# Own rows loaded already transposed, multiplied unnormalised, and scaled in PSUM

**Profiler page.** One profiled execution on the slowest core, in us unless ns is written; L12 is line 12 of the kernel. 1 busy time (PEld: TensorE's weight loads), 2 busy tenths in 40 slices (PEclk: granted clock), 3 DMA queues, 4 the chain that ended last, 5 costly groups with the idle time before them and its releaser, 6 DMA issues.

```text
span 1357.0 us, 28623 instructions
## 1 busy us (share of the span) xinstructions
PE 1251.4 (92%) x6699; PEld 956.7 (71%) x6700; DVE 955.8 (70%) x3411; ACT 627.6 (46%) x1373; POOL 349.3 (26%) x336
## 2 busy tenths in 40 slices
PE   2299999999999999999999999999999999887557
PEld 2177777777777777777777777777777777665435
DVE  8677777777777777777777777777777777666433
ACT  2354454444444444444444444445555555454431
POOL 7521112211221122111221122212232222443420
PEclk9999999999999999999999999999999999988769
DMA  4322222222232222222222222222222222221100
GB/s 134 81 74 87 75 69 67 90 67 75 67 84 72 74 68 80 76 74 69 71 85 74 68 67 74 82 75 67 68 72 77 80 69 67 78 79 48 46 25 24
DMA packets 73029, 97.75 MB, mean 72 GB/s; under 512 B 29477, under 2 KB 39668, under 8 KB 72894
## 3 DMA queue, kind: packets, MB, share of 16 engines
q1 hardware_dynamic: 58120, 50.80, 13.6%
q0 software_dynamic: 14176, 45.64, 11.0%
q10 hardware_dynamic: 598, 0.07, 0.0%
HBM read 75.95 MB, written 20.60 MB: 71 GB/s over the span
## 4 chain that ended last, share of the span: by engine, by line
PE 87%; DVE 3%; POOL 3%; ACT 3%; issue 2%; DMA 2%; DVEq 0%; POOLq 0%; ACTq 0%
PE h_ps L749 19%; PE z_ps L667 10%; PE z_ps L668 10%; PE z_ps L669 10%; PE t_ps L690 7%; PE y_ps L667 6%; PE y_ps L668 5%; PE y_ps L669 5%; PE m_ps L679 4%; PE r_ps L743 3%; PE h_ps L759 3%; PE y_ps L722 2%; POOL wg_lo L443 1%; ACT msg_hi L565 1%; PE r_ps L767 1%
## 5 line engine op out<-in xcount | busy, mean ns | idle before, releaser
L479 POOL TENSOR_TENSOR msg_lo<-msg,msg_hi 128x512 f16<-128x512 f32 x116 | 133.9, 1156 | 874.0 <-ACT msg_hi L565 873.9
L449 POOL DMA_INDIRECT in_node<-in_x,edge x158 | 159.5, 1010 | 40.5 <-issue 35.9
L667 PE MATMUL y_ps<-w_hi,ht_hi 128*128 128x512 f32 x316 | 134.0, 424 | 0.0
L667 PE MATMUL z_ps<-wg_hi,xt_hi 128*128 128x512 f32 x316 | 132.8, 420 | 0.2 <-issue 0.2
L867 DVE BATCH_NORM_STATS2 stat_e<-in_node 128x6 f32<-128x512 f32 x174 | 111.9, 683 | 25.0 <-DMA in_node<-in_x,edge_further 15.3
L668 PE MATMUL z_ps<-wg_lo,xt_hi 128*128 128x512 f32 x316 | 125.8, 398 | 0.0
L667 PE MATMUL z_ps<-wg_hi,mt_hi 128*128 128x512 f32 x316 | 125.1, 396 | 0.5 <-issue 0.5
L668 PE MATMUL y_ps<-w_lo,ht_hi 128*128 128x512 f32 x316 | 125.5, 397 | 0.0
L669 PE MATMUL y_ps<-w_hi,ht_lo 128*128 128x512 f32 x316 | 125.2, 396 | 0.0
L669 PE MATMUL z_ps<-wg_hi,xt_lo 128*128 128x512 f32 x316 | 125.1, 396 | 0.0
L668 PE MATMUL z_ps<-wg_lo,mt_hi 128*128 128x512 f32 x316 | 124.8, 395 | 0.0
(11 more groups left out here) (153 smaller groups left out, 2712.6 us busy)
## 6 DMA issues: line engine op xcount, KB each, us to landing
x_in<-in_x SPq DMA_DIRECT2D x78, 256.0 KB, 2.6
out<-o_sb SPq DMA_DIRECT2D x78, 256.0 KB, 2.1
rdeg<-deg_rows SPq DMA_DIRECT2D x79, 64.5 KB, 2.9
in_node<-in_x,edge POOLq DMA_INDIRECT x158, 3.6
w_stage<-in_w_gnn SPq DMA_DIRECT2D x2, 1024.0 KB, 8.1
w_stage<-in_w SPq DMA_DIRECT2D x2, 1024.0 KB, 5.2
edge<-edge_list SPq DMA_DIRECT2D x79, 2.0 KB, 1.8
in_node<-in_x,edge_further POOLq DMA_INDIRECT x16, 3.5
```

What stands on the lines that cost most here:

```text
L449: pool.indirect_dma_start(out=raw[:, slot, a, :], out_offset=None, in_=x[:, :], in_offset=bass.IndirectOffsetOnAxis(ap=edges[:, a, 0:1], a ...
L479: pool.tensor_tensor(msg_lo[:, a, :], msg[:, a, :], msg_hi[:, a, :], op=ALU.subtract).then_inc(s_mlo, 1)
L667: nc.tensor.matmul(bank[:, :], hi[:, c, :], w_hi[:, w_from + c, :], start=start and c == 0, stop=False)
```

**Old kernel.**

| | before |
|---|---|
| median of 3 runs | 1357.91 us |
| profiled execution, its own time | 1358.59 us |
| span of its trace | 1357.0 us |
| mean granted TensorE clock | 0.974 |
| TensorE busy | 1251.4 us (92%) |
| VectorE busy | 955.8 us (70%) |
| ScalarE busy | 627.6 us (46%) |
| GpSimd busy | 349.3 us (26%) |
| chain that ended last, TensorE's share | 87% |
| edge items split (`msg_lo`) | 116, in 79 tiles |
| trips for items beyond the second | 8, two items each |
| waits of TensorE for `msg_lo` | 46.9 us, 16 times |
| waits of TensorE for `x2t_hi` before the router | 1.4 us, 2 times |

**Task.**

```python
def _layernorm(x, axis=-1, eps=1e-05):
    m = jnp.mean(x, axis=axis, keepdims=True)
    v = jnp.var(x, axis=axis, keepdims=True)
    return (x - m) / jnp.sqrt(v + eps)

def _L0_gnn_ref(x, w, edge_index):          # x (10000, 512) f32, w (512, 1024)
    msgs = x[src]
    summed = jax.ops.segment_sum(msgs, dst, num_segments=x.shape[0])
    deg = jax.ops.segment_sum(jnp.ones_like(dst, dtype=x.dtype), dst, num_segments=x.shape[0])
    neighbor_mean = summed / jnp.maximum(deg, 1.0)[:, None]
    message = jnp.concatenate([x, neighbor_mean], axis=-1)
    return jax.nn.relu(jnp.einsum('of,nf->no', w, message))

x = x + _L0_gnn_ref(_layernorm(x, axis=-1), L0_gnn_w, edge_index)
x = x + _L0_ffn_ref(_layernorm(x, axis=-1)[None], ...)[0]   # 8 experts of width 64, top 2
```

**Patch.** The host hands over a transposed copy of `x` besides `x` itself. Each tile's columns of it are loaded by DMA into `xt_in`, split into `xt_hi` and `xt_lo` straight from there, and multiplied without normalisation. So that the row mean drops out, the first half of the graph weights has its column mean taken off at the start: TensorE multiplies it by a matrix of ones, VectorE subtracts the result over 512. ScalarE then scales the own product in PSUM by 1/deviation of each row (the lane 0 of `scale`, which now has four slots), and the mean's product is added onto that. ScalarE's `xn`, and TensorE's four transposes of it in each tile, are gone.

```diff
+            def load_xt(k, c):
+                n = rows_of(k, c)
+                sync.dma_start(xt_in[:, c % 4, :, 0:n],
+                               xt[:, bass.ds(node_tile(k, c) * P, n)].rearrange("(a p) n -> p a n", p=P)
+                               ).then_inc(s_xt[c % 4], 16)
...
             for t in range(4):
                 load_x(0, t)
+            for t in range(4):
+                load_xt(0, t)
             sync.dma_start(w_stage[:, KC:2 * KC, :], wg_v[:, KC:2 * KC, :]).then_inc(s_wg[1], 16)
...
                         load_x(k, c + 4)
+                        wait_apart(sync, (s_xtlo, u + 1))
+                        load_xt(k, c + 4)
...
             for hi, c, at, s in chunks:
                 act.wait_ge(s, 16)
+                if hi is wg_hi and c < KC:
+                    act.wait_ge(s_wc, c + 1)
                 act.activation(hi[:, c, :], w_stage[:, at, :], ACT.Copy).then_inc(s_whi, 1)
...
                     act.activation(x2t_hi[:, :, :], t2_ps[:, :].rearrange("p (c n) -> p c n", c=KC), ACT.Copy).then_inc(s_x2hi, 1)
+                if nx1:
+                    act.wait_ge(s_zk, u + 2)
+                    act.activation(z_ps[(c + 1) % 2][:, :], z_ps[(c + 1) % 2][:, :], ACT.Copy,
+                                   scale=scale[:, (c + 1) % 4, 0:1]).then_inc(s_zs, 1)
                 if nx2:
-                    act.wait_ge(s_xt, v + 1)
-
-                    act.activation(xt_hi[:, :, :], t13_ps[:, :].rearrange("p (c n) -> p c n", c=KC), ACT.Copy).then_inc(s_xthi, 1)
+                    act.wait_ge(s_xt[(c + 2) % 4], 16 * (uses(k, c + 2, 4) + 1))
+                    act.activation(xt_hi[:, :, :], xt_in[:, (c + 2) % 4, :, :], ACT.Copy).then_inc(s_xthi, 1)
...
                     act.wait_ge(s_es, t * EDGE_STEPS + EDGE_STEPS)
-                    at_least(act, s_xt, w)
-                    act.activation(xn[:, :], x_in[:, (c + 3) % 4, :], ACT.Identity, bias=shift[:, 0:1],
-                                   scale=scale[:, 0:1]).then_inc(s_xn, 1)
...
+                    if b == 0 and c == c1:
+                        pe.wait_ge(s_wg[0], 16)
+                        pe.wait_ge(s_const, 11)
+                        for a in range(KC):
+                            last = nc.tensor.matmul(z_ps[0][:, :], ones[:, :], w_stage[:, a, :],
+                                                    start=a == 0, stop=a == KC - 1)
+                        last.then_inc(s_wmean, 1)
...
                     pe.wait_ge(s_mtlo, u + 1)
-                    product(z_ps[c % 2], mt_hi[:, c % 2, :, :], mt_lo[:, c % 2, :, :], wg_hi, wg_lo, KC, False, True).then_inc(s_z, 1)
+                    pe.wait_ge(s_zs, u + 1)
+                    product(z_ps[c % 2], mt_hi[:, c % 2, :, :], mt_lo[:, c % 2, :, :], wg_hi, wg_lo, KC, False, True, True).then_inc(s_z, 1)
...
-                    product(z_ps[(c + 1) % 2], xt_hi, xt_lo, wg_hi, wg_lo, 0, True, False)
+                    product(z_ps[(c + 1) % 2], xt_hi, xt_lo, wg_hi, wg_lo, 0, True, True).then_inc(s_zk, 1)
...
                 if nx2:
-                    pe.wait_ge(s_xn, v + 1)
-                    at_least(pe, s_htlo, u)
-                    at_least(pe, s_xtlo, v)
-                    transpose_rows(t13_ps, xn[:, :]).then_inc(s_xt, 1)
                     at_least(pe, s_mtlo, v)
                     sum_item(items_to(pe, further, v), 0, True)
...
             dve.memset(x_in[:, 0, :], 0.0).then_inc(s_zero, 1)
+            dve.memset(xt_in[:, 0, :, :], 0.0).then_inc(s_zero, 1)
...
+                if c0 == blocks[1][0]:
+                    dve.wait_ge(s_wmean, 1)
+                    for a in range(KC):
+                        dve.scalar_tensor_tensor(w_stage[:, a, :], z_ps[0][:, :], -1.0 / D, w_stage[:, a, :],
+                                                 op0=ALU.mult, op1=ALU.add).then_inc(s_wc, 1)
...
-                    dve.tensor_tensor(xt_lo[:, :, :], t13_ps[:, :].rearrange("p (c n) -> p c n", c=KC),
+                    dve.tensor_tensor(xt_lo[:, :, :], xt_in[:, (c + 2) % 4, :, :],
                                       f32(xt_hi[:, :, :]), op=ALU.subtract).then_inc(s_xtlo, 1)
```

More of the change, by code:

```diff
@@ L36, in uses, with moe_gnn_kernel @@
     return UNROLL // slots * k + c // slots
-def moe_gnn_kernel(nc, x, edges, dst, w_gnn, w_router, b_router, w1, b1, w2, b2, out):
+def moe_gnn_kernel(nc, x, xt, edges, dst, w_gnn, w_router, b_router, w1, b1, w2, b2, out):
     N, D = x.shape
@@ L137, in moe_gnn_kernel @@
         weight = sb("weight", [P, LANES])
-        scale = sb("scale", [P, LANES])
+        scale = sb("scale", [P, 4, LANES])
         shift = sb("shift", [P, LANES])
-        xn = sb("xn", [P, D])
+        xt_in = sb("xt_in", [P, 4, KC, P])
         xt_hi = sb("xt_hi", [P, KC, P], F32R)
@@ L220, in moe_gnn_kernel @@
         s_norm = sem("norm_steps")
-        s_xn = sem("xn_ready")
         s_xn2 = sem("xn2_ready")
-        s_xt = sem("x_transposed")
+        s_xt = [sem(f"xt_loaded{p}") for p in range(4)]
+        s_zk = sem("own_multiplied")
+        s_zs = sem("own_scaled")
+        s_wmean = sem("weight_means")
+        s_wc = sem("weights_centred")
         s_xthi = sem("xt_hi_ready")
@@ L372, in load_edges @@
                                ).then_inc(s_rdeg[c % 4], 16)
-            sync.wait_ge(s_zero, 1)
+            sync.wait_ge(s_zero, 2)
             for t in range(4):
                 load_x(0, t)
+            for t in range(4):
+                load_xt(0, t)
             sync.dma_start(w_stage[:, KC:2 * KC, :], wg_v[:, KC:2 * KC, :]).then_inc(s_wg[1], 16)
@@ L554, in guess_rstd, with item_rows, item_hi, second @@
                 act.activation(guess[:, lanes], ln_v[:, lanes], ACT.Exp, scale=-0.5).then_inc(s_guess, 1)
-            def item_rows(n, slot, a, first):
+            def item_rows(n, slot, a, first, at):
                 at_least(act, s_mlo, buffer_free(n, first))
                 act.activation(msg[:, a, :], raw[:, slot, a, :], ACT.Identity, bias=shift[:, 1 + a:2 + a],
-                               scale=scale[:, 1 + a:2 + a]).then_inc(s_msg, 1)
-            def item_hi(n, slot, a, first):
+                               scale=scale[:, at, 1 + a:2 + a]).then_inc(s_msg, 1)
+            def item_hi(n, slot, a, first, at):
                 at_least(act, s_sum, buffer_free(n, first))
                 act.activation(msg_hi[:, a, :], raw[:, slot, a, :], ACT.Identity, bias=shift[:, 1 + a:2 + a],
[L566 to L572, removed]
+                               scale=scale[:, at, 1 + a:2 + a]).then_inc(s_mhi, 1)
+            def second(n, slot, at):
+                item_rows(n, slot, 1, False, at)
+                item_hi(n, slot, 1, False, at)
+            def trip(v, slot, at):
                 def run(n):
@@ L577, in run @@
                     for a in range(ITEMS):
-                        item_rows(n + a, slot, a, False)
-                        item_hi(n + a, slot, a, False)
+                        item_rows(n + a, slot, a, False, at)
+                        item_hi(n + a, slot, a, False, at)
                 return run
@@ L595, in period @@
                     with act.If(items > 1):
-                        second_item(act, v, c + 2, further, lambda n: second(n, c % 2))
+                        second_item(act, v, c + 2, further, lambda n: second(n, c % 2, (c + 2) % 4))
                 if cur:
@@ L606, in period @@
                 if nx2:
-                    more_trips(act, v, items, further, (trips,), (trips,), trip(v, 2), lambda j, n: trip(v, 3)(n))
+                    more_trips(act, v, items, further, (trips,), (trips,), trip(v, 2, (c + 2) % 4),
+                               lambda j, n: trip(v, 3, (c + 2) % 4)(n))
                 if cur:
@@ L633, in period @@
                     act.wait_ge(s_es, t * EDGE_STEPS + EDGE_STEPS)
-                    at_least(act, s_xt, w)
-                    act.activation(xn[:, :], x_in[:, (c + 3) % 4, :], ACT.Identity, bias=shift[:, 0:1],
-                                   scale=scale[:, 0:1]).then_inc(s_xn, 1)
-                    item_rows(n, (c + 3) % 2, 0, True)
-                    item_hi(n, (c + 3) % 2, 0, True)
+                    item_rows(n, (c + 3) % 2, 0, True, (c + 3) % 4)
+                    item_hi(n, (c + 3) % 2, 0, True, (c + 3) % 4)
             act.wait_ge(s_small, 16 * 7)
@@ L662, in _, with product @@
             pe.reg_mov(further, 0)
-            def product(bank, hi, lo, w_hi, w_lo, w_from, start, stop):
+            def product(bank, hi, lo, w_hi, w_lo, w_from, start, stop, onto=False):
                 for c in range(KC):
-                    nc.tensor.matmul(bank[:, :], hi[:, c, :], w_hi[:, w_from + c, :], start=start and c == 0, stop=False)
-                    nc.tensor.matmul(bank[:, :], hi[:, c, :], w_lo[:, w_from + c, :], start=False, stop=False)
+                    nc.tensor.matmul(bank[:, :], hi[:, c, :], w_hi[:, w_from + c, :], start=start and c == 0, stop=False,
+                                     skip_group_check=onto)
```

(19 more changed lines are left out.)

**Predicted.** TensorE, 92% busy, was taken to bound the kernel; 1357.9 - 6.9 (transposes) + 7.5 (centring) - 0.8 (xn) + about 1 (wake-ups) gave near 1358.5 us, 8 times in 10 between 1350 and 1366.

**Effect.** Faster: a run takes 0.74% less time than it did.

The changed kernel takes 1347.85 us, the median of 4 runs (1347.61 to 1349.9), against 1358.31 us before: a ratio of 0.9926, with a 95% interval of 0.9909 to 0.9944. That is 10.5 us, or 0.74%, faster, and just under the range given.

A forecast was written before the change was run, and what follows sets the result against it.

The forecast's parts named there:

- a TensorE that does not wait for ScalarE's copy of the transposed xn2: Before the router: nearly all removed transposes count, about 1331 us; strongest way to the faster side, chance 0.28.
- the 34 us of transposes: Four transposes per tile off TensorE, about 0.43 us, 34 us over 79 tiles if all kept; most expected lost.
- 16 tiles with a second item: Tiles whose second item's sums, 0.42 us, fill the shadow of ScalarE's copy: each keeps 0.43 us, 6.9 us.
- The roughly 1 us for wake-ups: One-item tiles, where TensorE waits for x2t_hi: a few hundredths lost on the wake-up, about 1 us in the sum.
- 7.5 us for centring: Setup: four f32 matmuls, 6.8 us, and the first subtraction, 0.7, make the weights' split about 7.5 us later.
- 0.8 us for the normalised copy on ScalarE: Setup: ScalarE's xn, ahead of the first messages, is saved, 0.8 us.
- The four centring matmuls: Setup on TensorE: four f32 matmuls of 512 columns, estimated at 1.7 us each, 6.8 in all.
- the sum, 1357.9 - 6.9 + 7.5 - 0.8 + 1: Whole kernel: 1357.9 us less second-item saving, plus centring, less saved xn, plus wake-ups: near 1358.5 us, within 0.2%.

**Why the prediction was wrong.**

It forecast no change, 1358.5 us, with 8 chances in 10 between 1350 and 1366; the kernel took 1347.85 us, 10.5 us (0.74%) less than before.

The main cause of the measured outcome is not in the work that was removed. The change's new tiles shifted, in SBUF, the four operands that TensorE loads for the graph layer's products (xt_hi, xt_lo, mt_hi, mt_lo) onto starts at a multiple of 256 bytes, and the 24 matmuls per tile that use them came to stand 227 instead of 233 ns apart: 10.6 us over the kernel in the profiled executions. This is shown both ways. In the kernel before, with nothing of the change, moving those operands by 32 bytes brought 227 ns and 1352.27 us, a ratio to the kernel before of 0.9957 (0.9943 to 0.9971); in the profiled execution its span is 10.1 us shorter, in the medians 6.5, and where the rest goes is open. In the changed kernel, moving them off by 32 bytes brought 233 ns back and 1354.58 us, a ratio of 0.9975 (0.9963 to 0.9986). The tiles behind the four moved too, by 64 bytes; but with those moved by multiples of 256 in the changed kernel, the four took 232 ns when they were 128 bytes on and 227 when they were 256 or 512 on. So the intended part of the change is worth about a quarter of a per cent, and the accident of placement the larger part. The time came out on the faster side, to which the prediction gave a chance of 0.28, but not in the way that it named, a TensorE that does not wait for ScalarE's copy of the transposed xn2: that wait was met 57 times, against 2 before.

Point by point:

- That most of the 34 us of transposes would be lost was right. The transposes lay in the shadow of ScalarE's copy of the transposed xn2, which the router needs. The transposes of the 55 one-item tiles behind the first period shrank by 23.9 us in all, and the stretch from the first edge sum to the router grew by 23.7. With four idle transposes put back the kernel took 1357.8 us, 10 us more and not 34.
- That 16 tiles with a second item keep 0.43 us each, 6.9 us, was right: their transposes shrank by 7.0 us, and putting idle ones back cost them 7.2. The roughly 1 us for wake-ups did not come: from the first transpose of xn2 to the router it is 1.28 us in a one-item period, against 1.29 before.
- The setup was put at 7.5 us for centring less 0.8 us for the normalised copy on ScalarE, 6.7 us. In the profiled executions the second mean product starts 6.5 us later. That the size agrees is partly luck: the first edge sum is 4.0 us later, and the rest came with 7 us at a granted clock of 0.51, which the prediction did not have. In two executions of the changed kernel with pads that had no such stretch, the second mean product starts only 2.0 and 2.9 us later than before. The four centring matmuls took 5.1 us where 6.8 was estimated. Without the centring the kernel took 1343.22 us, 4.6 us less.
- The step that failed is a premise of the sum, 1357.9 - 6.9 + 7.5 - 0.8 + 1: that only the four transposes leave TensorE's time and that every matmul that stays keeps its spacing of before. The spacing of 24 matmuls per tile was put at no change without a reason; it fell from 233 to 227 ns. The missing term is -10.6 us, more than any term that stood in the sum. With it, and without the 1 us, the same sum gives about 1347; as its setup term fits partly by luck, so does this.

What is not shown is why the start of a loaded operand spaces the matmuls, nor which of the four matter, as they were moved together. The weight loads of the mean's product keep their mean of 188 ns at either place in the traces.

**What to carry to other kernels.**

When a change adds, drops or resizes a tile, everything allocated behind it moves: before crediting or blaming the change, compare the spacing of matmuls that it did not touch, and test the new addresses alone with a pad in the old kernel. Work taken off the busiest engine is worth only what the next wait in its order leaves of it: look for what runs beside the work on another engine, here a 0.60 us copy on ScalarE that hid 0.43 us of transposes in each one-item tile. Where matmuls bind, trying other starts for the operands that they load, a multiple of 256 bytes first, costs a few bytes of padding, here for 0.4% without any other edit; which start is fast has to be measured for each product.

**What the runs showed of the hardware.**

- In the graph products, f32r matmuls of 512 columns, the place of the loaded operands set the spacing: 227 ns at starts that are a multiple of 256 bytes (768, 1024 and 1280 past a multiple of 2048), 232 to 233 ns at 736, 800, 832 and 896. The Trainium skill, in SBUF — State Buffer, section Operand start alignment, asks that an operand start at a multiple of its element size and says that this is about legality, its runs having timed nothing. All starts here meet that rule, and the traces show up to 6 ns between them.
- It is not a rule for all operands: the expert layer's x2t_lo, at a multiple of 256 in the kernel before with pads, stood 232 ns apart per matmul, and 229 ns in the kernel before, where its start is only a multiple of 64. The expert layer's second product took 3.33 us with its operands at 800, 832 and 864 past a multiple of 2048, and 3.31 and 3.29 us at 896 and 960, none of them a multiple of 256.
- The clock in the setup differed between executions that do the same work: in six profiled executions of the changed kernel, one without pads and five with, the first period took 13.5 us in two and 16.1 to 16.6 us in four, the longer ones with a stretch of some 7 us at about half clock (0.51 in the kernel without pads). This moves the total by 3 us and blurs comparisons of single runs. What brings it on is not shown.
